# Two recurrent layers with feed-forwards on one core: the second recurrence among the products with w_down, the shared expert in 32 stages

## The chip, the cores and the metric

One NeuronCore of one Trainium2 chip runs the whole program; the other cores do nothing. The metric is the device time of one execution in microseconds, as the median of several. A page of the profile and a trace describe one profiled execution. In it PE is TensorE (PEld its weight loads), ACT ScalarE, DVE VectorE, POOL GpSimd, SP SyncE, and SPq the queue in which SyncE issues DMAs. L684 is line 684 of the kernel before.

## The reference

The input x is 64 sequences of 64 steps of 256 values, so 4096 tokens.

```
x = x + FFN0(LSTM(x))            # FFN0: int4 weights, 16-bit fake quantisation of every intermediate
x = x + MOE(RNN(x))
LSTM: a = x_t Wx + b + h Wh; c = sig(f) c + sig(i) tanh(g); h = sig(o) tanh(c)
FFN0: gate, up = q(x Wg'), q(x Wu'); o = q(q(gate q(sig(gate))) up); return o Wd'
RNN:  h_t = tanh(h_{t-1} Wh + x_t Wx + b)
MOE:  p = softmax(t Wr + br); weights = the two largest p, at their experts
      shared = gelu(t sw1 + sb1) sw2 + sb2
      out = shared + sum_e weights_e (gelu(t rw1_e + rb1_e) rw2_e + rb2_e)     # 8 experts of 256x512x256
```

Each q() divides by the maximum over the whole tensor, so no stage of FFN0 starts before the one ahead of it has ended.

## The kernel before

Every engine has its own instruction stream, written out by hand in the order in which it runs; semaphores tie them. SyncE's queue, too, is worked off in order: a wait in it holds every DMA behind it. All matrix products are in float16, with each operand split into a high and a low part and three products for two operands (high with high, low with high, high with low); weights are scaled by 256 (WS).

**Up to 488 us.** The LSTM (64 steps), then three passes over gate and up with their maxima. Neither is touched.

**Products with w_down, 488 to 565 us.** The 32 tiles of 128 tokens are worked in 16 pairs n (PAIRS), four pairs to a chunk. ScalarE turns o into integers (L989), VectorE splits them (L1376, L1378), TensorE multiplies (`down_products`, L626, 36 matmuls a pair). VectorE adds the result to x (L1385), ScalarE makes the high part (L995), VectorE the low part (L1388), and TensorE turns both (`x2_transpose`, L640) for pair n - 4; ScalarE copies them to xh and xl (L1000).

**Second recurrence.** `rnn_step(t)`: a bias matmul (L676), twelve narrow matmuls with x and twelve with h (L684) into one bank; ScalarE takes the tanh (L1029), VectorE the high and the low part (L1406, L1408), which the next step needs. The first eight steps stand alone, from 565 us. Beside them ScalarE and VectorE make the float16 parts of the first two experts' weights (`expert_high` L1034, `expert_low` L1413) from two stage buffers that SyncE loads (L352, 512 KB each).

**Superchunks, 584 to 782 us.** `superchunk(c, with_rnn)` runs eight times, each on eight steps of tokens (four tiles). TensorE's order: four up products of the shared expert (L742), each followed by a step of the recurrence for the next superchunk; the router's matmuls in between (L724); counts of the chosen tokens (L757 to L760); turned rows (L768); four down products (L778) among the other four steps, and the second biases (L786). ScalarE does gelu twice (float32 and float16, L1070), tanh, and Exp for the softmax (L1052). VectorE ranks the eight logits by comparing each with each, and works out for each token its two places in the lists of rows. POOL then writes each tile's rows (tokens, weights, destination) to the HBM tensor `rows` with two indirect DMAs per tile (L436). The eighth superchunk has no recurrence; it ends with the table of units (`unit_table`), and POOL fills up the last tile of each expert's list.

**Units, 782 us to the end.** 39 units of 256 rows of one expert: SyncE loads a unit by a transpose DMA and a plain one (L363, L366), four ahead; TensorE does up and down products (L839, L856); POOL adds the results to `out` by indirect DMAs (L474), which wait for the shared part to be stored (`store_base`, L341).

Of the kernel before, what the change touches and what calls it, by code (L numbers as in the profile page):

```python
# [5 lines left out]
ALU = mybir.AluOpType  # L6
# [8 lines left out]
ds = bass.ds  # L15
# [13 lines left out]
E = 8  # L29
# [5 lines left out]
NEXT = ((0, 1), (2, 3), (4,), (5,))  # L35
BLOCK = 1024
# [9 lines left out]
EARLY_FILLS = 2  # L46
# [20 lines left out]
K_COLS = K_TRASH + RING * HALVES  # L67


def mixed_layers(nc, a, rows_dram, out):  # L70
# [6 lines left out]
    with ExitStack() as ctx:  # L77
# [16 lines left out]
        xl_v = xl[:, :].rearrange("p (k t n) -> p k t n", k=KD, n=N)  # L94
        wt_h = sb("wt_h", [P, PIECES, D], F16)
# [36 lines left out]
        chosen = sb("chosen", [P, 4, E], F16)  # L132
        carry = sb("carry", [P, 2, E], F32)
        row_j = sb("row_j", [P, 4, TOP_K], U32)
        w9 = sb("w9", [P, 4, SLOTS], F32)
        w9x = sb("w9x", [P, 4, 3 * SLOTS], F16)
# [8 lines left out]
        w9t = tmp[0:3 * SLOTS, 3072:3328].bitcast(F16)  # L145
        cmp_a = tmp[:, 3584:3840].rearrange("p (t e j) -> p t e j", e=E, j=E)
        cmp_b = tmp[:, 3840:4096].rearrange("p (t e j) -> p t e j", e=E, j=E)
# [38 lines left out]
        stage = tmp[:, 0:2048].rearrange("p (m c) -> p m c", m=2)  # L186
# [4 lines left out]
        def h1(part_, ht):  # L191
# [4 lines left out]
        rows = wt_h[:, :, :].rearrange("p q c -> p (q c)")[:, 0:4 * ROW].rearrange("p (t c) -> p t c", c=ROW)  # L196
        empty = wt_l[:, :, :].rearrange("p q c -> p (q c)")[:, 0:ROW]
        rows32 = wt_h[:, :, :].rearrange("p q c -> p (q c)")[:, 0:4 * ROW].bitcast(F32).rearrange(
# [4 lines left out]
        place = spare[:, 48:48 + 4 * E].rearrange("p (t e) -> p t e", e=E)  # L203
        place_j = spare[:, 80:80 + 4 * TOP_K * E].rearrange("p (t j e) -> p t j e", j=TOP_K, e=E)
# [4 lines left out]
        lg, zz, ee, rank = (spare[:, at:at + 4 * E].rearrange("p (t e) -> p t e", e=E) for at in range(384, 512, 4 * E))  # L209
# [3 lines left out]
        xr = [xh[:, u * HALVES * ROW:(u + 1) * HALVES * ROW].rearrange("p (h c) -> p h c", h=HALVES) for u in range(RING)]  # L213
        xr32 = [xh[:, u * HALVES * ROW:(u + 1) * HALVES * ROW].bitcast(F32).rearrange("p (h c) -> p h c", h=HALVES)
                for u in range(RING)]
        XT = 2 * KD * UROWS
        xrt = [xl[:, u * XT:(u + 1) * XT] for u in range(RING)]
        H = HT * UROWS
        h1r = [xl[:, RING * XT + 2 * u * H:RING * XT + 2 * (u + 1) * H] for u in range(2)]
# [8 lines left out]
        d_stage = [sem("d_stage1"), sem("d_stage2")]  # L228
# [23 lines left out]
        down, x2_new, x2_hi, x2_lo, x2_tr, x2_out = (  # L252
            sem(s) for s in ("down", "x2_new", "x2_hi", "x2_lo", "x2_tr", "x2_out"))
        e_hi, e_lo = sem("e_hi"), sem("e_lo")
        b1_tr, b1_ready = sem("b1_tr"), sem("b1_ready")
        r_sum, r_tanh, r_hi, r_lo = sem("r_sum"), sem("r_tanh"), sem("r_hi"), sem("r_lo")
        d_const, empty_made, d_rows = sem("d_const"), sem("empty_made"), sem("d_rows")
        d_fill = [sem(f"d_fill{e}") for e in range(E)]
        placed_sum, row_ps, row_copied, row_tail, row_idx, filled = (
            sem(s) for s in ("placed_sum", "row_ps", "row_copied", "row_tail", "row_idx", "filled"))  # L260
        table, rows_go, result_go = sem("table"), sem("rows_go"), sem("result_go")
# [5 lines left out]
        up1, gelu, split_lo, down1, added = (  # L267
            sem(s) for s in ("up1", "gelu", "split_lo", "down1", "added"))
        route, route_step, route_z, route_e, w9_done, w9_tr, w9t_done, route_c, carried = (
            sem(s) for s in ("route", "route_step", "route_z", "route_e", "w9_done", "w9_tr", "w9t_done", "route_c", "carried"))  # L270
# [5 lines left out]
        ROUTE_STEPS = 19  # L276
# [4 lines left out]
         C_T1, C_T2, C_T3, C_T4, C_R) = range(20)  # L281

# [16 lines left out]
        def _(sp):  # L299
# [35 lines left out]
            st1 = stage[:, 0, :].rearrange("p (k c) -> p k c", k=KD)  # L335
            st2 = stage[:, 1, :].rearrange("p (k c) -> p k c", k=HT)

# [6 lines left out]
            sp.wait_ge(o_lo, BLOCKS)  # L344
            for q in range(SLOTS):
                e = (q + E) % SLOTS
                s1 = w1_v[:, e] if e < E else a["L1_ffn_sw1"].rearrange("(k p) c -> p k c", p=P)
                s2 = w2_v[:, e] if e < E else a["L1_ffn_sw2"].rearrange("(k p) c -> p k c", p=P)
                for m, (dst, src) in enumerate(((st1, s1), (st2, s2))):
                    if q:  # L350
                        sp.wait_ge(e_lo, 2 * q + m - 1)
# [4 lines left out]
            for s in range(SLOTS - 4, SUPERS):  # L356
                store_base(s)
            sp.wait_ge(d_rows, 16 * (TOP_K * TILES + 1))
            sp.wait_ge(table, TABLE_STEPS)

            def load(i, u):
# [4 lines left out]
                sp.dma_start(xr[u][:, :, 2 * D:ROW].bitcast(I16),  # L366
# [1301 lines left out]
```

## Time and profile before

| | |
|---|---|
| median of 3 runs | 1014.47 us (1013.06 to 1014.63) |
| the profiled execution | 1012.93 us, its span 1011.2 us |
| mean granted clock of TensorE | 0.958 |
| busy: TensorE, VectorE, ScalarE, POOL | 893.1, 647.9, 472.4, 239.0 us |
| first product with w_down | 488.5 us |
| first superchunk | 584.3 us |
| first unit | 781.7 us |

Busy time of an engine is a mean over stages with different limits, so the windows by stage come first, and the chain that ended last (followed back from the last instruction to what released each step) says which engine bounded a stage. A row of groups gives a line's instructions with their mean duration; "idle before" is the engine's idle time just ahead of them and what ended it.

### The profile page before, as it was taken

Reading aid. Unit: us, or ns where it says so; the run is one execution under the profiler, and the core shown is the slowest. Engines: PE = TensorE matmul, PEld = TensorE weight load, DVE = VectorE, ACT = ScalarE, POOL = GpSimd, SP = SyncE. Lnnn points to the kernel's source line nnn. Section 1 sums busy time; section 2 is a strip of 40 time slices with the busy share of each in tenths; the row PEclk is TensorE's granted clock in tenths of the full one; section 3 lists DMA queues with packets and bytes.
Section 4 is the critical chain, followed back from the end, with each engine's and each line's share of the span. In section 5 each row is a group of like instructions: output and inputs, shape, how many; then the busy total and the mean of one; then the engine's idle time right before and its main releaser. Section 6 shows DMA issues by size and latency. Waiting matters only on the chain.

```text
span 1011.2 us, 33810 instructions
## 1 busy us (share of the span) xinstructions
PE 893.1 (88%) x12502; PEld 672.5 (67%) x12503; DVE 647.9 (64%) x1506; ACT 472.4 (47%) x805; POOL 239.0 (24%) x211
## 2 busy tenths in 40 slices
PE   4899999997998777799789889999994999999992
PEld 3899999996444333244578756666663888888881
DVE  5477776556643999799765466666674555565551
ACT  3233333334543999588555555555551333333330
POOL 1000000000000000000000014444436666656554
PEclk9899999998999899999799989999996999999996
DMA  9500000000000000000001323343434777777763
GB/s 232 143 0 0 0 0 2 1 0 2 0 0 1 1 0 0 0 1 0 1 2 42 101 62 109 117 109 130 131 98 111 139 105 107 101 100 103 98 85 42
DMA packets 87219, 57.51 MB, mean 57 GB/s; under 512 B 56049, under 2 KB 81028, under 8 KB 87174
## 3 DMA queue, kind: packets, MB, share of 16 engines
q1 hardware_dynamic: 71278, 33.61, 15.3%
q0 software_dynamic: 15856, 23.27, 12.4%
q8 instruction: 31, 0.51, 0.2%
q14 instruction: 14, 0.11, 0.0%
q10 hardware_dynamic: 40, 0.01, 0.0%
HBM read 19.19 MB, written 28.27 MB: 47 GB/s over the span
## 4 chain that ended last, share of the span: by engine, by line
PE 73%; DVE 8%; issue 7%; ACT 6%; DMA 2%; POOL 1%; DVEq 1%; SPq 0%; POOLq 0%; ACTq 0%
PE ps L600 11%; PE ps L839 10%; PE ps L523 10%; PE ps L856 9%; PE ps L539 9%; PE ps L626 5%; PE ps L684 4%; PE ps L778 4%; PE ps L742 3%; DVE maxes L1317 2%; PE ps L513 2%; DVE big L1337 2%; ACT big L968 1%; ACT tmp L965 1%; PE ps L676 1%
## 5 line engine op out<-in xcount | busy, mean ns | idle before, releaser
L474 POOL DMA_INDIRECT out<-tmp,wt_l x78 | 126.0, 1615 | 82.3 <-issue 52.6
L1106 ACT ACTIVATE tmp<-ps,b_t 128x256 f32<-128x256 f32 x156 | 65.5, 471 | 158.8 <-PE ps L839 158.8
L600 PE MATMUL ps<-xh,wt_h 128*128 (+1 forms) x288 | 112.0, 389 | 30.4 <-DVE maxes L1317 22.4
L839 PE MATMUL ps<-xl,big 128*128 128x256 f16 x936 | 111.2, 276 | 9.4 <-DMA xl<-rows 8.2
L600 PE MATMUL ps<-xh,wt_l 128*128 (+1 forms) x288 | 111.6, 387 | 0.0
L600 PE MATMUL ps<-xl,wt_h 128*128 (+1 forms) x288 | 111.2, 386 | 0.0
L1317 DVE TENSOR_REDUCE maxes<-big x72 | 87.7, 1220 | 35.5 <-ACT big L957 28.7
L856 PE MATMUL ps<-big,xl 128*128 x936 | 108.4, 273 | 0.0
L839 PEld LDWEIGHTS ps<-xl,big 128*128 x936 | 91.9, 99 | 23.9 <-issue 12.2
L523 PEld LDWEIGHTS ps<-big 128*128 128x128 f16 x3072 | 95.3, 99 | 17.8 <-issue 17.8
L523 PE MATMUL ps<-big 128*128 128x64 f16 x3072 | 103.2, 195 | 3.7 <-issue 3.7
L436 POOL DMA_INDIRECT rows<-wt_h,row_j x64 | 75.2, 1175 | 128.4 <-ACT wt_h L1057 75.2
L539 PE MATMUL ps<-big 128*128 128x64 f16 x3072 | 102.8, 194 | 1.1 <-issue 1.1
L539 PEld LDWEIGHTS ps<-big 128*128 128x128 f16 x3072 | 97.2, 99 | 2.4 <-issue 1.3
L856 PEld LDWEIGHTS ps<-big,xl 128*128 128x128 f16 x936 | 91.6, 98 | 10.6
L428 POOL MEMSET wt_l<- 128x532 f16 x1 | 0.5, 541 | 346.2 <-PE ps L626 346.2
L905 ACT ACTIVATE big<-ps 128x384 f32<-128x384 f32 x64 | 31.4, 491 | 101.1 <-PE ps L539 101.1
L600 PEld LDWEIGHTS ps<-xh,wt_h 128*128 128x128 f16 x288 | 28.6, 99 | 74.0 <-DVE maxes L1317 25.8
L1601 DVE CAST xl<-tmp 128x512 f16<-128x512 f32 x78 | 33.7, 432 | 66.7 <-ACT tmp L1106 66.4
L626 PE MATMUL ps<-wt_h,big 128*128 128x256 f16 x384 | 68.6, 281 | 8.4 <-DVE big L1378 8.4
L424 POOL COPY tmp<-xn 128x256 f32 x30 | 14.0, 467 | 197.7 <-PE ps L502 190.8
L1603 DVE TENSOR_TENSOR xl<-tmp,xl 128x512 f16<-128x512 f32 x78 | 54.0, 693 | 2.7
(240 smaller groups left out, 1730.6 us busy)
## 6 DMA issues: line engine op xcount, KB each, us to landing
tmp<-in_L_ffn_rw SPq DMA_DIRECT2D x16, 512.0 KB, 4.4
out<-xn SPq DMA_DIRECT2D x16, 256.0 KB, 5.3
rows<-wt_l POOLq DMA_DIRECT2D x1, 1862.0 KB, 9.2
xn<-in_x SPq DMA_DIRECT2D x2, 768.0 KB, 16.8
out<-tmp,wt_l POOLq DMA_INDIRECT x78, 3.9
big<-in_L_cond_Wx SPq DMA_DIRECT2D x1, 1024.0 KB, 5.7
big<-in_L_cond_Wh SPq DMA_DIRECT2D x1, 1024.0 KB, 8.0
xn<-in_x SPq DMA_DIRECT2D x2, 512.0 KB, 13.2
```

The costliest lines, as they stand in the source:

```text
L436: pool.indirect_dma_start(rows_dram[:, :], bass.IndirectOffsetOnAxis(index, 0), src, None, bounds_check=E * REGION - 1, oob_is_err=False). ...
L474: pool.indirect_dma_start(out[:, :], bass.IndirectOffsetOnAxis(dst_i[:, at:at + 1], 0), yr[u][:, h * D:(h + 1) * D], None, bounds_check=T ...
L523: pe.matmul(o, w[:, cols], v, start=False, stop=False, skip_group_check=True)
L539: mm = pe.matmul(o, w[:, cols], v, start=False, stop=low == 1, skip_group_check=True)
L600: mm = pe.matmul(o, w[:, piece, k * P:(k + 1) * P], r[x][:, k, :, :], start=n == 0, stop=n == 5)
L626: mm = pe.matmul(ps[:, j, h * D:(h + 1) * D], big16[:, ds(at, P)], w[:, pieces, cols], start=it == 0 and h == 0 and w is wt_h and x == 0, ...
L684: mm = pe.matmul(ps[:, 6, o * N:(o + 1) * N], w[:, cols], (lo if low else hi)(k), start=False, stop=last and low == 1, skip_group_check=True)
L839: mm = pe.matmul(ps[:, 2 * (u % 2) + ht // 2, (ht % 2) * UROWS:(ht % 2 + 1) * UROWS], big16[:, ds(e * EXP + low * 1024 + k * H1 + ht * P, P)],
L856: mm = pe.matmul(ps[:, 6 + u % 2, h * D:(h + 1) * D], h1r[u % 2][:, at:at + P], big16[:, ds(e * EXP + 2048 + wp * 1024 + ht * D, D)], star ...
L1106: ins = act.activation(hfr[u % 2][:, ht * UROWS:(ht + 1) * UROWS], ps[:, 2 * (u % 2) + b, (ht % 2) * UROWS:(ht % 2 + 1) * UROWS], ACT.Gelu ...
L1317: return dve.tensor_reduce(out_, in_, AX.X, ALU.max, apply_absolute_value=True)
L1603: dve.tensor_tensor(lo, hfr[u % 2][:, cols], hi, ALU.subtract).then_inc(u_lo, 1)
```

## The change

- **Recurrence.** Steps 0 to 32 stand among the products of pairs 5 to 15, three to a pair (`RNN_FROM`, `RNN_SLOTS`), the others two to a stage. The x part of step t + 1 follows step t, in two banks by turns. ScalarE writes the tanh twice: as float16 straight into xh (`r_hi`) and as float32 (`r_full`); VectorE only makes the low part.
- **Turning x2.** The two transposes of a pair on TensorE and ScalarE's copies go. SyncE turns both parts by two DMA transposes from SBUF to SBUF (128x512 float16 each), once `x2_lo` of the pair is there.
- **Weights.** One stage buffer instead of two, and 18 parts in the order `PARTS`: eleven among the products (part n - 5 with pair n), seven in the stages `FILL_AT`. SyncE issues the load of part n - 4 behind the transposes of pair n.
- **Shared expert.** 32 stages of one hidden tile (128 of 512) for four tiles of tokens; the down product follows `LAG` = 3 stages later. All loops are unrolled.
- **Routing.** Four batches of eight tiles (two superchunks), at stages 0, 4, 9 and 16. The two largest logits are found by maximum and a comparison with an order code instead of all pairs. The softmax's exponential is made from tanh: (1 + u) / (1 - u) with u = tanh(z/2). Router and places have no up products between them any more; eight tiles need 8 + 36 count matmuls instead of 2 x (4 + 10).
- **Ends.** The last batch's rows are scattered while stages 18 to 34 run, and the base rows of the last two superchunks are stored behind the loads of the first four units. POOL's rows wait for the scatter of the batch before, by a semaphore per superchunk (`d_rows[s]`).

`rnn_tanh`, `x2_sum`, `x2_high`, `x2_low`, `part_high` and `part_low` are the single operations of the parts above with their old shapes; `x2_high(n)` waits for `x2_new` of pair n, `x2_low(n)` for `x2_hi`, `part_high(i)` for the load of part i, `part_low(i)` for `part_high(i)`.

```diff
+RNN_FROM = 5
+RNN_SLOTS = 3
+EARLY = (PAIRS - RNN_FROM) * RNN_SLOTS
+LAG = 3
+STAGES = 4 * SUPERS
+BATCH_AT = (0, 4, 9, 16)
+BT = 8
...
+PARTS = ((0, 0), (0, 1), (1, 0), (1, 1), (2, 0), (2, 1), (3, 0), (8, 0), (8, 1), (3, 1), (4, 0), (4, 1),
+         (5, 0), (5, 1), (6, 0), (6, 1), (7, 0), (7, 1))
+EARLY_PARTS = 11
+FILL_AT = (13, 15, 19, 21, 23, 25, 27)
...
-                    sp.dma_start(dst, src).then_inc(d_stage[m], 16)
-                if q >= 4:
-                    store_base(q - 4)
...
+            def load_part(i):
+                e, m = PARTS[i]
+                if m:
+                    src = w2_v[:, e] if e < E else a["L1_ffn_sw2"].rearrange("(k p) c -> p k c", p=P)
+                else:
+                    src = w1_v[:, e] if e < E else a["L1_ffn_sw1"].rearrange("(k p) c -> p k c", p=P)
+                if i:
+                    sp.wait_ge(e_lo, i)
+                sp.dma_start(stage.rearrange("p (k c) -> p k c", k=HT if m else KD), src).then_inc(d_stage, 16)
+
+            for n in range(PAIRS):
+                sp.wait_ge(x2_lo, n + 1)
+                for dst, src in ((xh_t, x2h[n % 4]), (xl_t, x2l[n % 4])):
+                    sp.dma_start_transpose(dst[:, 2 * n:2 * n + 2, :, :].rearrange("p j k c -> p (j k) c"),
+                                           src).then_inc(d_x2[n % 4], 16)
+                if n >= RNN_FROM - 1 and n < PAIRS - 1:
+                    load_part(n - RNN_FROM + 1)
+            for i in range(EARLY_PARTS, len(PARTS)):
+                load_part(i)
+                if i - EARLY_PARTS < 4:
+                    store_base(i - EARLY_PARTS)
+            for s in range(4, 6):
                 store_base(s)
-            sp.wait_ge(d_rows, 16 * (TOP_K * TILES + 1))
             sp.wait_ge(table, TABLE_STEPS)
...
+                if i == RING - 1:
+                    for s in range(6, SUPERS):
+                        store_base(s)
...
-            down_turn(1, True)
-            with pe.Fori(2, CH) as cc:
-                down_turn(cc, False)
...
+            for n in range(4, PAIRS):
+                pe.wait_ge(x2_new, n - 3)
+                if n == RNN_FROM:
+                    rnn_x(0)
+                for it in range(IT):
+                    if n % 4 == 0:
+                        pe.wait_ge(o_lo, IT * (n // 4) + it + 1)
+                    mm = down_products(n // 4, n % 4, it)
+                    if it == IT - 1:
+                        mm.then_inc(down, 1)
+                    if n >= RNN_FROM and it % 2:
+                        rnn_step((n - RNN_FROM) * RNN_SLOTS + it // 2)
...
+            pe.wait_ge(x2_new, PAIRS)
             pe.wait_ge(b1_ready, 1)
-            pe.wait_ge(const_step, CONSTS)
-            pe.wait_ge(e_lo, 2)
-            with pe.Fori(0, SUPERS - 1) as c:
-                superchunk(c, True)
-                pe.wait_ge(r_lo, SUPER_T * c + 2 * SUPER_T)
-            superchunk(SUPERS - 1, False)
+            pe.wait_ge(e_lo, PARTS.index((E, 1)) + 1)
+            for m in range(STAGES + LAG):
+                t = EARLY + 2 * m
+                if m < STAGES:
+                    hidden_up(m)
+                if t < T:
+                    rnn_step(t)
+                if m in BATCH_AT:
+                    router(BATCH_AT.index(m))
+                if m - 1 in BATCH_AT:
+                    b = BATCH_AT.index(m - 1)
+                    places(b)
+                    row_turn(2 * b, 0)
+                    row_turn(2 * b, 1)
+                if m - 2 in BATCH_AT:
+                    b = BATCH_AT.index(m - 2)
+                    row_turn(2 * b + 1, 0)
+                    row_turn(2 * b + 1, 1)
+                if m >= LAG:
+                    hidden_down(m - LAG)
+                if t + 1 < T:
+                    rnn_step(t + 1)
+                if m - 2 in BATCH_AT:
+                    weight_turn(BATCH_AT.index(m - 2))
...
+            for n in range(4):
+                x2_high(n)
+            for n in range(4, PAIRS):
+                ints = [IT * (n // 4) + IT + it for it in NEXT[n % 4]] if n < PAIRS - 4 else []
+                if n > 4:
+                    x2_high(n - 1)
+                for slot in range(RNN_SLOTS):
+                    if n >= RNN_FROM:
+                        rnn_tanh((n - RNN_FROM) * RNN_SLOTS + slot)
+                    if slot < len(ints):
+                        o_integers(ints[slot], ints[slot] % IT, False)
+                    if slot == 2 and n >= RNN_FROM:
+                        part_high(n - RNN_FROM)
+            x2_high(PAIRS - 1)
...
+            for m in range(STAGES + LAG):
+                t = EARLY + 2 * m
+                if m < STAGES:
+                    gelu_pass(m, 0)
+                if t < T:
+                    rnn_tanh(t)
+                if m < STAGES:
+                    gelu_pass(m, 1)
+                if m - 1 in BATCH_AT:
+                    rows_out(2 * BATCH_AT.index(m - 1), 0)
+                if m - 2 in BATCH_AT:
+                    rows_out(2 * BATCH_AT.index(m - 2) + 1, 0)
+                if t + 1 < T:
+                    rnn_tanh(t + 1)
+                if m in BATCH_AT:
+                    half_tanh(BATCH_AT.index(m))
+                if m - 1 in BATCH_AT:
+                    rows_out(2 * BATCH_AT.index(m - 1), 1)
+                if m - 2 in BATCH_AT:
+                    rows_out(2 * BATCH_AT.index(m - 2) + 1, 1)
+                    weights_out(BATCH_AT.index(m - 2))
+                if m in FILL_AT:
+                    part_high(EARLY_PARTS + FILL_AT.index(m))
...
+            for n in range(4, PAIRS):
+                ints = [IT * (n // 4) + IT + it for it in NEXT[n % 4]] if n < PAIRS - 4 else []
+                if n > 4:
+                    x2_sum(n - 1)
+                for slot in range(RNN_SLOTS):
+                    if n >= RNN_FROM:
+                        rnn_low((n - RNN_FROM) * RNN_SLOTS + slot)
+                    if slot == 0 and n > 4:
+                        x2_low(n - 1)
+                    if slot < len(ints):
+                        o_split(ints[slot], ints[slot] % IT)
+                    if slot == 2 and n >= RNN_FROM:
+                        part_low(n - RNN_FROM)
...
+            for m in range(STAGES + LAG):
+                t = EARLY + 2 * m
+                if t < T:
+                    rnn_low(t)
+                if m in BATCH_AT:
+                    logits(BATCH_AT.index(m))
+                if m - 1 in BATCH_AT:
+                    weights(BATCH_AT.index(m - 1))
+                if m < STAGES:
+                    hidden(m)
+                if t + 1 < T:
+                    rnn_low(t + 1)
+                if m in BATCH_AT:
+                    top_two(BATCH_AT.index(m))
+                if m - 1 in BATCH_AT:
+                    places(BATCH_AT.index(m - 1))
+                if m - 1 == BATCH_AT[-1]:
+                    unit_table()
+                if m >= LAG and (m - LAG) % 4 == 3:
+                    add_shared((m - LAG) // 4)
+                if m in FILL_AT:
+                    part_low(EARLY_PARTS + FILL_AT.index(m))
```

## Rows read from the trace of the kernel before

**Rows 1.** Windows by stage: us, each engine's busy time (count), PEclk, DMA share, GB/s.
```profile
488.50:565.30 76.80, 72.11 (x667) 63.17 (x668) 45.45 (x76) 43.51 (x59) 0.00 (x0) 0.95 0.05 15
565.30:584.30 19.00, 12.05 (x241) 9.85 (x238) 9.08 (x22) 12.04 (x24) 1.97 (x3) 0.85 0.48 158
...
608.80:632.40 23.60, 22.37 (x334) 16.20 (x334) 15.73 (x55) 13.30 (x23) 9.60 (x9) 1.00 0.30 90
...
750.00:781.70 31.70, 16.38 (x134) 10.27 (x132) 16.52 (x58) 8.30 (x12) 21.15 (x21) 0.76 0.45 125
781.70:978.40 196.70, 195.53 (x1754) 172.00 (x1755) 116.22 (x253) 62.14 (x148) 121.48 (x80) 0.99 0.76 107
978.40:1011.20 32.80, 13.08 (x120) 11.48 (x118) 8.26 (x20) 3.36 (x8) 15.55 (x10) 0.75 0.35 41
```

**Rows 2.** Chain of waits, 476 to 615 us: start, us, what.
```profile
488.48 22.11 PE ps L626 x180
...
511.04 3.93 PE ps L626 x36
...
568.16 0.24 DVE xh L1406
568.44 0.22 PE ps L676
568.66 0.82 PE ps L684 x24
...
592.25 1.30 PE ps L742 x6
...
597.20 0.91 PE ps L768 x16
...
599.26 1.31 PE ps L778 x12
...
604.14 0.32 PE ps L786 x2
```

**Rows 3.** Groups by line, whole span, ScalarE's table loads: busy us, mean ns, idle before.
```profile
L1070 ACT ACT_TABLE_LOAD x8 | 10.3, 1283 | 28.4 <-PE ps L742 28.4
```

**Rows 4.** Groups by line, POOL, 608.8 to 632.4 us.
```profile
L436 POOL DMA_INDIRECT rows<-wt_h,row_j x9 | 10.9, 1216 | 14.3 <-ACT wt_h L1057 11.9 <-issue 2.4
```

**Rows 5.** DMA issues of the whole span: count, median us to landing.
```profile
rows<-wt_h,row_j POOLq DMA_INDIRECT x64, 3.9
```

**Rows 6.** Groups by line, 488.5 to 584.3 us, ScalarE and VectorE.
```profile
L989 ACT ACTIVATE tmp<-big,sc 128x1024 int16 x12 | 13.2, 1133 | 0.0
...
L1385 DVE SCALAR_TENSOR_TENSOR xn<-ps,sc,xn 128x512 f32<-128x512 f32 x8 | 6.0, 749 | 11.2 <-PE ps L626 11.2
...
L1388 DVE TENSOR_TENSOR tmp<-xn,tmp 128x512 f16<-128x512 f16 x8 | 5.5, 693 | 6.8 <-ACT tmp L995 6.8
...
L995 ACT ACTIVATE tmp<-xn 128x512 f16<-128x512 f32 x8 | 5.0, 630 | 20.3 <-DVE xn L1385 20.3
...
L1413 DVE SCALAR_TENSOR_TENSOR big<-tmp,big 128x1024 f16<-128x1024 f32 x4 | 4.9, 1225 | 3.5 <-ACT big L1034 3.5
...
L1034 ACT ACTIVATE big<-tmp 128x1024 f16<-128x1024 f32 x4 | 4.2, 1052 | 2.8 <-DMA tmp<-in_L_ffn_rw 2.8
...
L1408 DVE TENSOR_TENSOR xl<-cstate,xh 128x128 f16<-128x128 f32 x8 | 2.3, 292 | 0.3
...
L1029 ACT ACTIVATE cstate<-ps 128x128 f32<-128x128 f32 x8 | 2.2, 275 | 2.7 <-PE ps L684 2.5
```

**Rows 7.** Line 363 on SyncE's queue: min/median/max ns, first and last start.
```profile
L363 SPq DMA_TRANSPOSE xl<-rows x39: 1246/1253/1443, 777.3 to 974.9; - x39
```

**Rows 8.** Line 352 on SyncE's queue, and its time from issue to landing.
```profile
L352 SPq DMA_DIRECT2D tmp<-in_L_ffn_rw x16: 367/370/384, 577.3 to 727.0; - x16
...
DMA to landing us min/median/max: 3.8/4.4/4.9
```

**Rows 9.** Chain of waits, 615 to 790 us: start, us, what.
```profile
777.26 4.34 DMA xl<-rows
```

More of the change, by code:

```diff
@@ L440, in superchunk_rows @@
             def superchunk_rows(s, between=None):
-                pool.wait_ge(row_idx, s + 1)
-                pool.wait_ge(row_tail, 2 * s + 2)
-                pool.wait_ge(row_copied, 2 + 2 * s + 2)
-                pool.sem_inc(rows_go, 1)
-                for tt in range(4):
+                b, first = s // 2, 4 * (s % 2)
+                pool.wait_ge(row_idx, b + 1)
+                pool.wait_ge(row_tail, 2 * b + 2)
+                pool.wait_ge(bank_free, row_use(s, 1) + 1)
+                for tt in range(first, first + 4):
                     for j in range(TOP_K):
-                        to_rows(rows[:, tt, :].bitcast(I16), row_j[:, tt, j:j + 1], d_rows)
-                    if tt == 2 and between is not None:
+                        to_rows(rows[:, tt, :].bitcast(I16), row_j[:, tt, j:j + 1], d_rows[s])
+                    if tt == first + 2 and between is not None:
                         pool.wait_ge(filled, HALVES)
@@ new lines, in rnn_h, with state @@
+            def rnn_h(t):
+                def state(low, k):
+                    if t == 0:
+                        return r0[:, low, k * N:(k + 1) * N]
+                    return (xl_t if low else xh_t)[:, (t - 1) // 2, k, (t - 1) % 2 * N:((t - 1) % 2 + 1) * N]
+                if t:
+                    pe.wait_ge(r_hi, t)
+                for low in (0, 1):
+                    if low and t:
+                        pe.wait_ge(r_lo, t)
+                    for o in range(KD):
+                        for k in range(KD):
+                            cols = slice(k * D + o * P, k * D + (o + 1) * P)
+                            for w in ((rh_h,) if low else (rh_h, rh_l)):
+                                mm = pe.matmul(ps[:, 4 + t % 2, o * N:(o + 1) * N], w[:, cols], state(low, k),
+                                               start=False, stop=low == 1, skip_group_check=True)
+                mm.then_inc(r_sum, 1)
@@ new lines, in hidden_up @@
+            def hidden_up(m):
+                c, ht = m // 4, m % 4
+                use = up_use(m)
+                if ht == 0:
+                    pe.wait_ge(r_lo, SUPER_T * (c + 1))
+                if use >= 3:
+                    pe.wait_ge(bank_free, use - 2)
+                n = 0
+                for k in range(KD):
+                    for low, v in ((0, xh_t), (1, xh_t), (0, xl_t)):
+                        at = E * EXP + low * 1024 + k * H1 + ht * P
+                        mm = pe.matmul(ps[:, use % 3, :], big16[:, at:at + P], v[:, 4 * c:4 * c + 4, k, :],
+                                       start=n == 0, stop=n == 5)
+                        n += 1
+                mm.then_inc(up1, 1)
@@ L738, in superchunk, with router @@
+            def router(b):
+                pe.wait_ge(r_lo, 2 * SUPER_T * (b + 1))
+                if b:
+                    pe.wait_ge(carried, b + 1)
+                for tt in range(BT):
                     n = 0
                     for k in range(KD):
[L740 to L742 removed]
+                        for w, v in ((wr_h, xh_t), (wr_l, xh_t), (wr_h, xl_t)):
+                            mm = pe.matmul(ps[:, 7, tt * E:(tt + 1) * E], v[:, BT * b + tt, k, :], w[:, k * E:(k + 1) * E],
+                                           start=n == 0 and tt == 0, stop=n == 5, skip_group_check=True)
@@ L743, in superchunk @@
                             n += 1
-                            if ht == 0:
-                                for _ in range(4):
-                                    last = next(routing)
-                    if ht == 0:
-                        last.then_inc(route, 1)
-                    mm.then_inc(up1, 1)
-                    rnn(ht)
-                pe.wait_ge(route_c, c + 1)
-                pe.wait_ge(gelu, 4 * c + 4 + 2)
-                for tt in range(5):
+                mm.then_inc(route, 1)
@@ L1425, in _ @@
+            x2_sum(PAIRS - 1)
+            x2_low(PAIRS - 1)
             dve.wait_ge(const_step, CONSTS)
```

653 lines of the change are left out of this document (253 added, 400 removed).

## The prediction, on record before the run

> **What bounds the kernel now.** I read the windows by stage first, because a mean over the span mixes stages with different limits. From 781.7 us on, TensorE is busy 195.5 of 196.7 us with the units of the routed experts, and 32.8 us of scatters close the span [rows 1]. The change leaves both as they are: same instructions, same count. Its whole field is 488.5 to 781.7 us, 293.2 us in four pieces: the products with w_down (76.8 us, TensorE 94% busy), eight steps of the second recurrence alone (19.0), seven superchunks of about 23.6 (TensorE 22.4 busy in each), and the last superchunk, where TensorE works 16.4 of 31.7 us. So before, idle TensorE sits in the last superchunk (about 15 us), in the lone steps (7) and in the products (5).
>
> The chain of waits gives the pitch of each piece of TensorE work, which is the price where TensorE bounds [rows 2]: a pair of tiles of the w_down products 3.93 us; a recurrence step 0.22 + 0.82 = 1.04, or 1.0 in the superchunks; six up matmuls 1.30; twelve down matmuls 1.31; two bias matmuls 0.32; sixteen row transposes 0.91. One hand-over between engines is some 0.04 (VectorE ends at 568.40, TensorE starts at 568.44).
>
> **The part that looks like the gain.** After the change steps 0 to 32 stand among the products of pairs 5 to 15, three to a pair: 3.93 + 3 x 1.04 = 7.0 us a pair if TensorE bounds. The other 31 steps stand two to a stage, in stages 0 to 15 of 35. Exp becomes a tanh, so no table is loaded between gelu and exponential: 15 loads, of which the eight ahead of gelu cost 1.28 us each and stood in TensorE's way [rows 3]. The last superchunk's scatter goes behind stages 18 to 34.
>
> TensorE work from stage 0 to the first unit: 32 ups 41.6, 32 downs 41.9, 8 bias groups of 0.64 = 5.1, 31 steps 31.0, the rows of 8 superchunks at 0.91 = 7.3, 32 weight transposes at the rows' 57 ns = 1.8 [rows 2]. The router's 4 x 48 narrow matmuls stand alone now, at the recurrence's 34 ns (0.82 for 24) 6.5; places, 4 x 44 such, 6.0. Sum 141. On top: (a) three first stages without a down matmul, where the recurrence's own latency shows, about 1 us each: 3; (b) a clock ramp: windows with TensorE 52% and 63% busy have a granted clock of 0.76 and 0.85, against 1.00 in full superchunks [rows 1], so the stages start low: 2; (c) VectorE's wait for d_rows in stage 5. The scatter of batch 0 is 16 indirect DMAs of 1.22 us with 0.3 between (2.4 us of issue in 8 gaps), and lands 3.9 later, 28 us after the end of stage 1 [rows 4, 5]; VectorE gets to that wait after stages 2 to 5, about 21 us, so it stands some 7. Rnn_low of the next stage is queued behind it, and TensorE has nearly a stage of other work to cover it: 3; (d) the last sums and weight parts in the stages of 2.6 us: 2. Together 151 us, bounds 145 and 163. The scatter of the last batch is hidden: 16 + 2 scatters at 1.52 us and a landing of 3.9 are 31 us, and seventeen stages of 2.6 us and 5 bias groups are over 45, so the first four units are loaded when TensorE comes to them. If that cover went, it would cost at most what stands there now, 15 us.
>
> **The part that costs.** In the products the change ties a ring of waits around each pair n. Follow one round, with the durations of [rows 6] and of the queue [rows 7, 8]:
> 1. VectorE ends x2_low(n), which it does behind the first of pair n+1's three steps. SyncE waits for exactly this before it goes on.
> 2. SyncE issues two DMA transposes of 128x512. None of that shape or from SBUF is in the trace. The nearest row is the transpose of 256x512 from HBM: 1.25 us of the queue. The floor is a plain DMA's 0.37. Half the rows, half the time, and a fixed part: I take 0.8 each, bounds 0.37 and 1.25. With 0.15 between: 1.9.
> 3. Only then comes load_part(n-4), 512 KB, queued behind both transposes: landing 3.8 to 4.9, median 4.4. I take 4.4.
> 4. ScalarE's part_high waits for that load, 1.05. Its queue runs in order, so x2_high and the next tanh stand behind it.
> 5. VectorE's part_low 1.22, and only then x2_sum of the next pair 0.75, on which x2_high waits: 0.63.
> 6. The two tanh of the next pair's first step, 2 x 0.28, rnn_low 0.29, x2_low 0.69. That closes the ring.
> The engines' part is 1.05 + 1.22 + 0.75 + 0.63 + 0.56 + 0.29 + 0.69 = 5.2, eleven hand-overs of about 0.05 are 0.6, SyncE and the DMA 1.9 + 4.4 = 6.3: 12.1 us a round, against 7.0 of TensorE. Nothing in the round can overlap another, as there is one stage buffer and each engine takes its queue in order. The integer work of o (2.3 us a pair on ScalarE and VectorE) fits in the DMA's time. So I take 12.0 us, ten rounds and one closing one.
>
> Bounds: 0.37 and a 3.8 landing give 10.6; 1.25 and 4.9 give 13.7; if the load only starts when the second transpose has landed (4.34 from issue in the unit's load [rows 9]), about 16. Two of the rounds also meet POOL's fill of the dummy rows; I leave that in the bounds.
>
> One rule speaks against this step more than the trace does. By the Trainium skill, VectorE: DVE Perf Modes, section The three transpose paths, a 128x128 block takes 1309 ns through the DMA crossbar and 390 ns on TensorE. A pair has eight blocks, so by that page the two transposes are 10.5 us instead of my 1.9 and a round 20.7, which would put the end some 95 us later than my sum does; this is an estimate from the page. The trace speaks against it: eight blocks (256x512) are there in 4.34 us, and TensorE turns sixteen blocks in 0.91.
>
> **The sum.** The first chunk of products ends at about 506.6 us (144 of the 180 matmuls in 22.1 us). VectorE then needs 4 x 2.25 us for pairs 0 to 3 (0.75 + 0.63 + 0.69 and hand-overs), and o's two blocks 2 x 1.13 at ScalarE's pace: 517.9. Sum, high, tanh, low of pair 4 and step 0: 3.1 more, so the first x2_low inside the ring ends at 521. Ten rounds: +120. The closing one runs without tanh and rnn_low, then two transposes must land (0.95 + 4.3) before gelu of stage 0: 12 - 1 + 5.3 = +16.3. Stage 0 starts at 657. Stages: +151 = 808, where before the first unit starts at 781.7. The units and the tail stay 229.5. That is a span of 1037.8, 26.6 longer than 1011.2. The profiled execution has 1.7 us around its span (1012.93), so 1039.5; the median of the runs shown is 1.5 above that execution, so 1041.
>
> In differences: 488.5 to stage 0 goes from 95.8 to 168.8 us, +73 for 25 more steps in it (25 us of TensorE's work); stage 0 to the first unit goes from 197.4 to 151, -46. Each microsecond of the round is 11 at the end; the break-even is a round of 9.6.
>
> What I cost at nothing: x2's eight transposes a pair (0.45 us of TensorE) are gone, which counts only if TensorE bounds; the tanh twice instead of tanh and cast (0.56 for 0.28 + 0.23); base stores of the last two superchunks behind four unit loads, hidden, as their 5 us are over before POOL has a unit's result; the unrolled loops, since step 1 of before, at 568.44, stands unrolled and keeps its 1.04 [rows 2]; the routing's chain over 64 instead of 32 elements, half as many rounds.
>
> **The rivals.**
> A (my forecast, 0.61): the round is 10.6 to 13.7 us. By 905.8 + 11 rounds + 3.2 that is 1026 to 1060.
> B (0.14): the loads hide, TensorE bounds at 7.0 us. All but the rounds is 521 + 4.3 + 151 + 229.5 = 905.8, so 905.8 + 11 x 7.0 + 3.2 = 986. For it speak the TensorE-bound products of before and the 15 us of idle that the scatter's cover takes. It decides as soon as queue, DMA and landing are under 3.8 us together, since the engines' part and hand-overs are 5.8 of the 9.6. Against it: 3.8 is the shortest landing of a load by itself.
> C (0.12): the transposes hold up the load behind them, the round is 14 to 16: 1063 to 1085.
> D (0.04): a transpose costs several times what the nearest row says, 5 us each, and the round is 20 to 21: 1129 to 1140. This is also what the page's figure gives.
> E (0.09): ring as forecast, but the stages are bound by the recurrence or by the ScalarE queue rather than TensorE: a step is then r_sum, two tanh, rnn_low and h-products, about 1.6 us with a gelu of 0.69 ahead, 1.5 us more in 16 stages: +24, 1065.
>
> **How the numbers follow.** B is the only case that is clearly faster, and a landing below all those seen adds a little: faster 0.16. A change of less than 0.2% (2 us) is about what this kernel's runs can't tell from none; a round of 9.4 to 9.8 has 0.03. Slower 0.81. Without B, D and the upper part of C and E about 8 in 10 lie in 1018 to 1076; A by itself is 1026 to 1060. I name 1041.
>
> **What would show it.** In the profile after: between about 520 and 640 us the load of a weight part starts right behind the end of x2_low and the second transpose; ScalarE's largest idle time there is in front of part_high, released by that DMA; TensorE is busy about 55 to 65% with the granted clock below 1; pairs come every 12 us. From stage 0 on TensorE is above 90% busy, and the first unit starts with no DMA wait. What would make me wrong: x2_low ending much earlier than the first step of a pair, a load that lands in 2 us, or ScalarE not waiting at part_high. If the pitch of pairs is 7 us, the ring is false and B holds; if it is over 14, the SyncE queue is the mis-sized term.

## The result and the profile after

The changed kernel takes 1034.1 us (median of 4 runs, 1031.15 to 1037.35) against 1013.76 (4 runs, 1011.8 to 1014.63): a ratio of 1.0203 with a 95% interval of 1.0168 to 1.0238, so about 2% slower, with the whole interval above 1. The forecast was 1041 with a range of 1018 to 1076. The profiled execution of the changed kernel took 1031.15 us, its span 1029.4, at a mean granted clock of 0.952 (before: 1012.93, 1011.2 and 0.958). The 13 runs of the kernel before that stand beside experiments 1 to 4 hold one of 2254 us, a slow run, which is left out of the ratios.

Windows of the changed kernel by stage, with the columns of [rows 1]: the first pairs' sums, the ten rounds of pairs with recurrence steps, the closing round, the stages up to the last routing, the last routing, the rest of the stages in two pieces, and the units with the tail.
```profile
489.20:519.00 29.80, 27.45 (x256) 23.11 (x257) 21.00 (x38) 17.68 (x22) 0.00 (x0) 0.90 0.19 34
519.00:634.30 115.30, 80.94 (x1115) 66.14 (x1115) 44.14 (x80) 37.99 (x92) 1.97 (x3) 0.90 0.35 87
634.30:648.70 14.40, 9.49 (x126) 6.58 (x124) 3.25 (x6) 2.33 (x6) 0.00 (x0) 0.66 0.30 75
648.70:736.00 87.30, 83.82 (x1333) 63.70 (x1330) 42.99 (x151) 47.10 (x113) 46.22 (x47) 0.94 0.28 92
736.00:762.00 26.00, 23.00 (x257) 16.04 (x254) 19.98 (x65) 14.90 (x23) 11.17 (x11) 0.93 0.36 119
762.00:780.00 18.00, 17.44 (x118) 10.89 (x116) 9.81 (x13) 10.94 (x16) 14.04 (x14) 1.00 0.62 204
780.00:800.40 20.40, 17.16 (x128) 12.12 (x128) 7.50 (x11) 6.86 (x11) 12.84 (x15) 1.00 1.06 246
800.40:1029.40 229.00, 207.71 (x1872) 183.15 (x1872) 124.73 (x273) 65.41 (x156) 124.98 (x78) 0.96 0.66 89
```
The difference of the spans, 18.2 us, has three pieces. From 488.5 us to stage 0 it was 95.8 us and is 160.2 (488.5 to 648.7): +64.4. From stage 0 to the first unit it was 197.4 and is 151.8 (to 800.4): -45.6. Units and tail were 229.5 and are 229.0. The stages gave back what was forecast; the products took more than they gave. In the ten rounds TensorE, 94% busy in the products of before [rows 1], works 80.9 of 115.3 us (70%).

Why, the chain of waits shows. One whole round of it (start, us, what):
```profile
529.80 0.61 DVE tmp L1406
530.43 1.19 SPq L383
531.66 1.27 SPq L383
532.98 3.88 DMA tmp<-in_L_ffn_rw
536.88 1.06 ACT big L1036
537.97 1.22 DVE big L1419
539.19 0.67 DVE xn L1400
539.88 0.63 ACT tmp L1022
540.51 0.17 ACT xh L1026
540.68 0.17 ACT cstate L1029
540.88 0.29 DVE xl L1412
541.17 0.61 DVE tmp L1406
541.80 1.19 SPq L383
```
No piece of it is TensorE. VectorE ends x2_low (L1406) at 530.4; SyncE issues its two transposes (L383); only then the load of the weight part starts, and ScalarE's part_high (L1036) waits for it; part_low, x2_sum, x2_high, the two tanh (the second, in float32, begins under the first, so that 0.17 of each are left), rnn_low, and x2_low again. From 530.43 to 541.80 that is 11.4 us.

Groups by line in 519 to 640 us (busy us, mean ns, then the engine's idle time just before and what ended it) show both sides of the wait:
```profile
L702 PE MATMUL ps<-xh,rh_h 128*128 128x64 f16 x124 | 12.4, 202 | 33.8 <-ACT xh L1026 33.8
L1036 ACT ACTIVATE big<-tmp 128x1024 f16<-128x1024 f32 x10 | 10.6, 1057 | 32.3 <-DMA tmp<-in_L_ffn_rw 24.3 <-DMA tmp<-in_L_ffn_sw 8.0
```
ScalarE stands 32.3 us in front of part_high, each time released by the load; TensorE stands 33.8 us in front of the step's h-products, released by the tanh that is queued behind part_high and x2_high. It is one wait seen twice, and it is nearly all of the 34.4 us that TensorE is idle in the ten rounds.

### The profile page after: what moved, and what is told of

Its sections match the earlier page's. It is cut to its first block, busy times and chain, and to the rows that moved or that the text cites. A ratio compares the mean times of both kernels' runs of the same rounds, so it can differ in the third digit from the quotient of the medians.

```text
span 1029.4 us, 32089 instructions
## 1 busy us (share of the span) xinstructions
PE 892.4 (87%) x12438; PEld 673.9 (65%) x12439; DVE 615.2 (60%) x1334; ACT 452.8 (44%) x827; POOL 227.7 (22%) x211
## 4 chain that ended last, share of the span: by engine, by line
PE 63%; DVE 13%; DMA 7%; ACT 7%; issue 5%; SPq 3%; POOL 0%; DVEq 0%; POOLq 0%; ACTq 0%
PE ps L640 11%; PE ps L868 10%; PE ps L563 10%; PE ps L885 9%; PE ps L579 9%; DMA tmp<-in_L_ffn_rw 4%; PE ps L760 3%; SPq L383 3%; PE ps L746 3%; DVE maxes L1334 2%; DVE big L1419 2%; PE ps L553 2%; DVE big L1354 2%; PE ps L666 2%; ACT big L1036 1%
## 5 line engine op out<-in xcount | busy, mean ns | idle before, releaser
L868 PE MATMUL ps<-big 128*128 128x256 f16 x936 | 110.3, 275 | 3.8 <-issue 3.1
L885 PE MATMUL ps<-big 128*128 x936 | 108.4, 273 | 0.0
L563 PEld LDWEIGHTS ps<-big 128*128 128x128 f16 x3072 | 95.1, 99 | 18.6 <-issue 18.6
L868 PEld LDWEIGHTS ps<-big 128*128 x936 | 91.6, 99 | 17.7 <-issue 6.2
L476 POOL DMA_INDIRECT rows<-wt_h,row_j x64 | 65.1, 1018 | 159.5 <-ACT big L1062 115.1
L885 PEld LDWEIGHTS ps<-big 128*128 128x128 f16 x936 | 91.6, 98 | 10.6
L579 PEld LDWEIGHTS ps<-big 128*128 128x128 f16 x3072 | 96.5, 99 | 3.0 <-issue 1.8
L666 PE MATMUL ps<-wt_h,big 128*128 128x256 f16 x384 | 77.9, 296 | 3.3 <-DVE big L1395 3.3
L1609 DVE CAST big<-tmp 128x512 f16<-128x512 f32 x78 | 34.0, 436 | 60.1 <-ACT tmp L1124 59.1
L1412 DVE TENSOR_TENSOR xl<-cstate,xh 128x128 f16<-128x128 f32 x64 | 18.6, 291 | 76.8 <-ACT cstate L1029 75.1
L464 POOL COPY tmp<-xn 128x256 f32 x30 | 13.5, 450 | 198.9 <-PE ps L542 191.7
## 6 DMA issues: line engine op xcount, KB each, us to landing
xn<-in_x SPq DMA_DIRECT2D x2, 512.0 KB, 13.5
```

What stands on the lines that cost most here:

```text
L476: pool.indirect_dma_start(rows_dram[:, :], bass.IndirectOffsetOnAxis(index, 0), src, None, bounds_check=E * REGION - 1, oob_is_err=False). ...
L563: pe.matmul(o, w[:, cols], v, start=False, stop=False, skip_group_check=True)
L579: mm = pe.matmul(o, w[:, cols], v, start=False, stop=low == 1, skip_group_check=True)
L666: mm = pe.matmul(ps[:, j, h * D:(h + 1) * D], big16[:, ds(at, P)], w[:, pieces, cols], start=it == 0 and h == 0 and w is wt_h and x == 0, ...
L868: mm = pe.matmul(ps[:, 2 * (u % 2) + ht // 2, (ht % 2) * UROWS:(ht % 2 + 1) * UROWS], big16[:, ds(e * EXP + low * 1024 + k * H1 + ht * P, P)],
L885: mm = pe.matmul(ps[:, 6 + u % 2, h * D:(h + 1) * D], h1r[u % 2][:, at:at + P], big16[:, ds(e * EXP + 2048 + wp * 1024 + ht * D, D)], star ...
```

## The experiments

All seven kernels start from the changed one; 1 to 3 change it alone, and from 4 on each stands on the one ahead of it. The first four ran on one chip, beside the kernel before at a median of 1013.3 us; the last three on another, with the kernel before at 1013.09. The changed kernel was not run again beside them: its 1034.1 belongs to a median of 1013.76 before, so the medians of before differ by less than 0.1%.

**1. The load ahead of the wait.** If the ring sets the pace, the weight part must leave the queue's place behind x2_low; nothing else changes.
```
         for n in range(PAIRS):
+            if n >= RNN_FROM - 1 and n < PAIRS - 1:
+                load_part(n - RNN_FROM + 1)
             sp.wait_ge(x2_lo, n + 1)
             ...two transposes...
-            if n >= RNN_FROM - 1 and n < PAIRS - 1:
-                load_part(n - RNN_FROM + 1)
```


> The load of part n-4 is issued ahead of the wait for x2_lo of pair n, so it starts as soon as the stage buffer is free. Ring theory (a round of 11.5 us = engines 5.1, two transposes 2.5, load 3.9): the load has a whole pair to land, the ring is open, and pairs come at TensorE's pace of 7.0 to 7.5 us; ten to eleven rounds lose 4 us each: 985 to 992 us. Rival 'transposes cost' (the queue time or the late landing of the two DMA transposes holds the recurrence): they are all still there, so 1028 to 1034. Rival 'steps among products are slow by themselves' (TensorE loses its clock or its pace by the mixture): also 1028 to 1034.

Measured: 993.45 us (992.53 to 995.14, 4 runs), ratio to before 0.9804 [0.9767, 0.984], span 992.0. SyncE's queue in the timeline (start, us, what) gives the pitch of the pairs, one xh transpose each:
```profile
569.70 1.19 SPq L385 DMA_TRANSPOSE xh<-tmp  x1
576.99 1.19 SPq L385 DMA_TRANSPOSE xh<-tmp  x1
584.27 1.19 SPq L385 DMA_TRANSPOSE xh<-tmp  x1
```
7.29 us a pair instead of 11.5, near the 7.0 that TensorE's pieces add up to. The chain of waits of such a pair has no DMA in it: part_high, part_low, x2_sum, x2_high, the tanh pair, rnn_low and about 2.6 us of TensorE's own work follow one another. Its windows, with the same columns, for the ten rounds (from the fifth pair's xh transpose at 519.43 to the fifteenth's at 598.85) and for the stages:
```profile
519.40:598.90 79.50, 74.10 (x1117) 61.91 (x1115) 43.95 (x80) 36.70 (x90) 1.98 (x3) 0.96 0.52 131
...
611.50:763.00 151.50, 141.34 (x1820) 102.66 (x1820) 80.28 (x238) 79.84 (x162) 84.18 (x84) 0.95 0.42 127
```
TensorE is 93% busy in the ten rounds, with the same number of matmuls. The stages still take 151.5 us and what follows 229.0 (763.0 to 992.0), both as in the changed kernel, so all 37.4 us of difference in the span lie before stage 0. Two lines moved in one queue turn the change from 2% slower into 2% faster: the ring is shown, and both rivals, that the transposes or the mixture of work cost the time, are refuted, as both are still there. The median lies 1.5 us above the range that was expected, 985 to 992. One round stands out in the chain of waits, and its extra 4.3 us (a pitch of 11.6 instead of 7.29) are more than this miss:
```profile
538.62 1.24 DVE big L1419
539.87 9.22 DMA tmp<-in_L_ffn_rw
549.11 1.06 ACT big L1036
```
A load of 9.22 us, where the median of all is 3.8. POOL's write of the dummy rows falls into the same rounds; experiment 6 tests whether it is the cause.

**2. The load between wait and transposes.** The same two lines directly behind `sp.wait_ge(x2_lo, n + 1)`: the load is still in the ring, the transposes' time in the queue is not. This is meant to measure the queue's term.

> The load stays behind the wait for x2_lo but goes ahead of the two transposes. Ring theory: only the 2.5 us of queue time leave the round, 9.0 us a round, 11 rounds: 27 us less than the changed kernel, 1003 to 1008 us. Rival 'transposes cost': they start 0.6 us later, so no less than 1030. If only the landing of the load counted and the queue ran beside it: 1031.

Measured: 1007.21 us (1003.42 to 1010.73, 10 runs), ratio 0.9943 [0.9922, 0.9964], span 1005.0. The ten rounds:
```profile
518.50:612.00 93.50, 79.43 (x1113) 65.38 (x1112) 43.65 (x80) 36.96 (x89) 1.97 (x3) 0.90 0.48 106
```
The time is in the expected range. 9.35 us a round, 2.2 less than the changed kernel's, where 2.5 of queue were taken out and 9.0 was expected. The landing stays in the ring: in its chain of waits the load stands with 4.16 and 5.34 us in two rounds that follow one another (at 565.40 and 574.51). But the experiment doesn't measure the queue's term alone: one load takes 6.48 us (at 544.69, beside POOL's write of the dummy rows), and in three of the ten rounds, those with the loads issued at 556.12, 584.80 and 602.76, the chain goes over TensorE's work and not over the load.

**3. The load behind the landing of the transposes.** The opposite direction, and the mechanism of rival C.
```
+            sp.wait_ge(d_x2[n % 4], 32 * (n // 4 + 1))
             load_part(n - RNN_FROM + 1)
```


> Adds one wait: the load is issued only when both transposes of the pair have landed. The second takes 2.5 us from issue to landing and 1.3 us of the queue, so a round gets 1.2 to 1.5 us longer. Ring theory: 11 rounds give 13 to 17 us more, 1044 to 1052 us. If the load were hidden or had slack: unchanged, 1031 to 1036.

Measured: 1041.8 us (1040.03 to 1043.38, 4 runs), ratio 1.028 [1.024, 1.032], span 1039.6.
```profile
519.10:643.80 124.70, 90.03 (x1117) 72.13 (x1114) 44.14 (x80) 37.75 (x91) 1.97 (x3) 0.81 0.29 81
```
The direction is as expected, the size is not: 7.7 us more than the changed kernel between the medians (10.2 between the profiled spans), where 13 to 17 were expected. 12.5 us a round, 0.94 more than the changed kernel instead of 1.2 to 1.5. In its chain the landing of the second transpose, 2.5 us, stands where that transpose's 1.27 in the queue stood, 1.2 more, and the load behind it lands in a median of 3.6 instead of 3.9, which gives 0.3 back. So the end moves with the ring in both directions: by the spans, 10 to 11 us for each microsecond of a round in all three experiments. It also prices C: 12.5 a round, not 14 to 16, since these transposes land in 2.5 us and not in the 4.34 of [rows 9]. TensorE counts as busy longer here (90.0 against 80.9) with the same number of matmuls, at a granted clock of 0.81 against 0.90, so it spends less of the stretch at the higher of its two levels. Its idle time is the same (34.7 against 34.4), and no piece of the ring is TensorE, so the clock doesn't set the pace of the round in either kernel.

**4. Parts earlier in the stages.** In the changed kernel the last seven weight parts come in stages 13 to 27, in front of tanh and sums. On top of experiment 1:
```
-FILL_AT = (13, 15, 19, 21, 23, 25, 27)
+FILL_AT = (3, 6, 8, 11, 13, 15, 18)
```
and the base stores behind all the loads.

> As e1_load_ahead, and the seven late parts move to stages 3, 6, 8, 11, 13, 15 and 18, with the base stores behind the loads. In the changed kernel a second ring of load, part_high and part_low (6.4 us a part against two stages of 2.6 us) stands in stages 19 to 27. Ring theory: 5 to 10 us less than e1. Rival: TensorE's three stages of lead cover it, and the places (VectorE) bound there: within 2 us of e1.

Measured: 992.63 us (989.57 to 993.02, 4 runs), ratio 0.9785 [0.9746, 0.9824], span 990.9: 0.8 us under experiment 1, less than the spread of either. The theory of 5 to 10 us is refuted, and the rival (within 2 us) holds: what these parts cost is less than the runs can tell. The changed kernel already said so: in its window 762 to 780, where three of the parts fall, TensorE works 17.4 of 18.0 us. What is left of TensorE's waits in 612 to 762 us (engine, line waited for: us, times, longest):
```profile
PE ps L700 <- ACT xh L1024: 4.7, 1, 4.7
PE ps L758 <- DVE xn L1527: 3.1, 1, 3.1
PE ps L790 <- DVE chosen L1481: 2.9, 3, 1.5
```
the start of stage 0, the first add_shared, and the routing's `chosen`.

**5. The places last in their stage.** TensorE waits 2.9 us for `chosen`, the result of VectorE's chain of eleven small operations. On top of experiment 4, TensorE's `places` and `row_turn` go behind `hidden_down` and the stage's second step, and ScalarE's `rows_out(·, 0)` behind the second tanh:
```
+                if m >= LAG:
+                    hidden_down(m - LAG)
+                if t + 1 < T:
+                    rnn_step(t + 1)
                 ...places and row_turn...
-                if m >= LAG:
-                    hidden_down(m - LAG)
-                if t + 1 < T:
-                    rnn_step(t + 1)
```


> As e4_parts_early, and TensorE takes the counts of places and the turned rows at the end of their stage, behind the down products and the second step; ScalarE copies the rows behind its second tanh. In e4 TensorE stands before the counts for VectorE's chosen experts in the stages behind the router batches 1, 2 and 3 (2.9 us, three times) and idles 4.7 of 22 us around the last batch. Theory 'the counts wait for VectorE's chain of eleven small operations': 3 to 7 us less than e4, 986 to 990. Rival 'the wait only moves, as the recurrence behind the places then waits': within 1.5 us of e4.

Measured: 992.8 us (991.21 to 993.54, 4 runs), ratio 0.9791 [0.9774, 0.9809], span 991.7: no change against experiment 4, so the rival holds and the theory of 3 to 7 us does not. The wait moved:
```profile
PE ps L700 <- ACT xh L1024: 4.6, 1, 4.6
PE ps L758 <- DVE xn L1527: 4.2, 1, 4.2
PE ps L700 <- DVE xl L1410: 0.5, 2, 0.3
PE ps L790 <- DVE chosen L1481: 0.2, 1, 0.2
```
Of the 2.7 us taken from `chosen`, 1.1 are back at add_shared and 0.5 at rnn_low's `xl`, which was no wait before; for the rest this view has no single line. The view shows where the waits went; that VectorE's chain is the reason in each place is argued from it, not tested.

**6. The dummy rows after the products.** On top of experiment 5, POOL writes them when the last pair of products is there:
```
-            pool.wait_ge(down, 8)
+            pool.wait_ge(down, PAIRS)
```


> As e5, and POOL writes the dummy rows (1.9 MB) after the last product with w_down instead of after pair 7. In e1 one weight load met that transfer and landed 9.2 us after issue instead of some 4, and TensorE idled 4.3 us at it. Theory 'the loads share the DMA engines with the dummy rows': 3 to 5 us less than e5. Rival: the write meets the last transposes of x2 or the first scatter instead and the gain goes there: within 1.5 us.

Measured: 988.07 us (986.85 to 991.05, 4 runs), ratio 0.9754 [0.973, 0.9778], span 985.5: 4.7 us under experiment 5, in the expected 3 to 5, with ratios whose intervals just meet and runs that don't (all four lie under the lowest of experiment 5). The ten rounds, and what follows up to stage 0:
```profile
518.20:593.20 75.00, 72.05 (x1105) 60.36 (x1104) 43.14 (x79) 36.01 (x89) 0.00 (x0) 0.99 0.48 114
593.20:604.00 10.80, 7.64 (x126) 5.39 (x122) 3.25 (x6) 2.17 (x5) 1.97 (x3) 0.84 0.72 212
```
POOL's three instructions (1.97 us) stand behind the rounds now. The xh transposes from 527.57 to 593.15 come every 7.28 or 7.29 us, without the gap of 11.6 (542.45 to 554.04) of experiment 1, and the longest landing of a load in this stretch is 5.0 us instead of 9.2. Stage 0 starts at 607.2 instead of 612.5. The long load is no accident of one run: the same round has one of 9.26 us in experiment 4 and of 9.12 in experiment 5, and with the write moved it is gone, in this kernel and in experiment 7. The collision is shown. Part of the gain is paid back where the write stands now: the last xh transpose takes 1.97 us of the queue and the last xl transpose 5.05 to land, where experiment 5 has 1.19 and 4.21. In the changed kernel no load met the write: it was issued at 545.9, behind that round's load (544.34, landed in 3.59), and landed 9.8 us later, as the next one began (555.43, 3.91).

**7. The routing's weights later on VectorE.** On top of experiment 6, `weights(b)` behind `hidden` and the second rnn_low, and `unit_table()` two stages later:
```
-                if m - 1 in BATCH_AT:
-                    weights(BATCH_AT.index(m - 1))
                 ...hidden, rnn_low(t + 1), top_two...
                 if m - 1 in BATCH_AT:
+                    weights(BATCH_AT.index(m - 1))
                     places(BATCH_AT.index(m - 1))
-                if m - 1 == BATCH_AT[-1]:
+                if m - 3 == BATCH_AT[-1]:
                     unit_table()
```


> As e6, and VectorE makes the router's weights behind hidden and the second rnn_low of their stage, and the table of units two stages later (stage 19). Theory 'VectorE's small operations hold the hidden parts around stage 17': 1 to 4 us less than e6. Rival: their sum is the same and the three stages of lead already hide it: within 1 us, or 1 to 2 more as POOL gets its rows later.

Measured: 986.37 us (983.91 to 989.36, 4 runs), ratio 0.9739 [0.9711, 0.9768], span 983.2. It is 1.7 us under experiment 6 with overlapping runs, so its own worth isn't decided. As a whole it is the best version: 2.6% faster than the kernel before, 4.6% faster than the change as it was made.

## Why the prediction was right, step by step

**Right in its mechanism.** The ring was the step that decided. The load stands right behind the second transpose, ScalarE's largest idle time is in front of part_high, the granted clock is below 1 (0.90), and experiments 1 to 3 move the end by moving this load alone. Two signs were off: TensorE's busy share in the rounds is 70% against "55 to 65%", and from stage 0 on it is 93% up to the first unit as a whole, but 88% and 84% in two of the four windows, where "above 90%" was forecast.

**The terms.** The first x2_low in the ring ended at 519.0 us (521 forecast). The ten rounds took 115.3 (120), the closing one 14.4 (16.3), the stages 151.8 (151), units and tail 229.0 (229.5). The misses, -2.0, -4.7, -1.9, +0.8 and -0.5 with the rounding, are the 8.4 us between the forecast span of 1037.8 and 1029.4. The first is partly a slip: 144 of the 180 matmuls in 22.11 us [rows 2] end at 506.2 and not 506.6 (measured: the first sum starts at 505.5). The upper terms of the round add up to 13.5 and not 13.7, which moves neither forecast nor verdict. Of the median, 1.5 came back: it lies 2.95 above the profiled execution, where I took 1.5 from the kernel before.

**Inside the round** errors worked against each other. SyncE's two transposes (L383) and their landing, over the whole span:
```profile
L383 SPq DMA_TRANSPOSE xh<-tmp x16: 1188/1192/1889, 507.7 to 644.7; - x16
...
L383 SPq DMA_TRANSPOSE xl<-tmp x16: 1257/1267/1281, 509.1 to 646.0; - x16
...
DMA to landing us min/median/max: 2.4/2.5/4.2
```
I took 0.8 us each ("half the rows, half the time"); they cost 1.19 and 1.27, the same as the 256x512 from HBM of [rows 7], the upper bound and not the middle: 2.5 with the gaps instead of 1.9, so +0.6 a round. The loads that follow, against [rows 8]:
```profile
L378 SPq DMA_DIRECT2D tmp<-in_L_ffn_rw x16: 367/581/907, 521.5 to 778.6; - x16
...
DMA to landing us min/median/max: 3.5/3.9/4.8
```
landed in a median of 3.9, not 4.4: -0.5. The rest is the engines' part: the tanh pair 0.34 instead of 0.56, x2_sum and x2_low 0.67 and 0.61 instead of 0.75 and 0.69, which makes 4.8 instead of 5.2, and its hand-overs in the round shown above come to 0.1 in all instead of 0.6. Together that is a round of 11.4 as shown, 11.5 in the mean of ten, against 12.1 by the forecast's terms. That the round came out within 5% is in part luck: the queue's term was a quarter too small, and three others were too large.

The Trainium skill, VectorE: DVE Perf Modes, section The three transpose paths, gives 1309 ns for a block of 128x128 through the DMA crossbar. The trace does not bear this out as a price per block: the four blocks of one transpose here land in 2.5 us, about half of the 5.2 that four blocks would make by it, an estimate from the page's figure. This is where the forecast followed the trace and was right to.

**The stages.** TensorE worked 141.4 us of the 151.8 (83.8 + 23.0 + 17.4 + 17.2), as the sum of 141 had it. The additions to it were right in size and partly wrong in place. Term (c), VectorE's wait for the scatter of batch 0, put at 3 us of TensorE's time, did not occur. The timelines of the changed kernel for VectorE and POOL, with the idle time and its releaser in brackets:
```profile
684.16 0.29 DVE L1512 TENSOR_REDUCE wt_l<-wt_l 128x16 f32<-128x128 f32 x1
684.48 0.17 DVE L1516 CAST row_j<-wt_l 128x16 uint32<-128x16 f32 x1
```
```profile
681.83 0.97 POOL L476 DMA_INDIRECT rows<-wt_h,row_j  x1 [0.30 <-issue]
...
685.69 0.97 POOL L476 DMA_INDIRECT rows<-wt_h,row_j  x1 [2.89 <-DVE wt_h L1518]
```
The sixteen scatters came every 1.27 us (0.97 each instead of the 1.22 of [rows 4]), so the last was issued at 681.8, and VectorE's small operations run on at 684.2 to 684.5 with no gap, though the one at 684.48 (L1516) carries the wait for these scatters. It is POOL that waits for VectorE (2.89 us), not VectorE for POOL. Unforeseen and of the same size is TensorE's wait for VectorE (waits of the changed kernel, 648.7 to 800.4 us):
```profile
PE ps L792 <- DVE chosen L1483: 2.9, 3, 1.5
PE ps L760 <- DVE xn L1529: 2.5, 2, 1.5
PE ps L702 <- ACT xh L1026: 2.0, 1, 2.0
```
2.9 us at the places, where the routing's chain over small tiles isn't done yet. I had costed that chain at nothing. Another 2.6 us stand in front of the first unit, and the profile names nothing that TensorE waits for there. Of the clock ramp (b), 2 us, about half is visible: in the window 652 to 655 us the granted clock is 0.59, near the lower of the two levels, and in the chain of waits the first six up matmuls take 2.16 us where the next six take 1.30, and the first twelve x-products 0.75 where the later ones take 0.46.

**The scatter of the last batch** is hidden as forecast: its last row is issued at 773.45 and POOL's last fill at 791.99, and the first unit starts at 800.43 without a wait for a DMA.

**The rivals.** B (the loads hide, 986 us) was not this kernel, but its arithmetic comes close: as soon as the load leaves the ring (experiment 1) the pairs come at 7.29, and without the collision (experiment 6, which also holds the edits of 4 and 5) the time is 988. C is refuted for the changed kernel and its price too: forced, it costs 12.5 a round. D falls with the transposes' 2.5 us of landing. E falls with TensorE busy 96% in 648.7 to 736.

**Open.** Why the changed kernel's own runs spread over 6 us (1031 to 1037), twice as much as before. The two long ones, with spans of 1034.7 and 1035.6, have the lowest mean granted clocks, 0.937 and 0.941, against 0.952 and 0.945 for 1029.4 and 1030.0; which of the two is the cause isn't shown. Two stage buffers for the weight parts, which would break the ring in another way, were not tried; nor was the old way of turning x2 on TensorE inside the new order.

## What to carry to other kernels

When a load stands in an in-order queue behind a wait, write down who sets that wait and who waits for the load; if the two lists meet, the load's whole latency is part of every round, and its price is the round's length above the busiest engine's work, times the number of rounds. Look first at what may go ahead of the wait, since a prefetch needs its buffer free and nothing more: here two lines in another order were worth 40 us. Below that, small waits of an engine that is itself full at another place only move (experiments 4 and 5), while a large background write deserves a look at what it runs beside (experiment 6).

## What the runs showed of the hardware

- A DMA transpose of 128x512 from on-chip memory takes SyncE's queue a median of 1.19 us (xh) and 1.27 (xl) and at most 1.89 in the changed kernel, as long as for 256x512 from HBM (1.25), against 0.37 for a plain load: its queue time did not fall with the number of rows. A plain load issued right behind one took 0.58.
- A load of 512 KB landed in a median of 3.6 us where the transposes ahead of it had landed, in 3.9 where it followed them at once, and in 9.1 to 9.3 when it was issued right behind POOL's write of the 1.9 MB of dummy rows (experiments 1, 4 and 5).
- POOL's indirect DMAs came every 1.27 us (0.97 + 0.30), against 1.22 + 0.3 in [rows 4].
- A float32 tanh issued right behind the float16 one of the same tile adds 0.17 us to the chain, not its own length of 0.27.
